# Three idle products in place of one between the first bias product and the first centring

## The diff under test

One entry of `WARM` goes from 1 to 3. It is used once, for the idle products between the one-column bias product and the wait for `w_p1`. The 8 entries otherwise stay.

```diff
-        WARM = (5, 1, 6, 3, 2, 6, 4, 3)
+        WARM = (5, 3, 6, 3, 2, 6, 4, 3)
```

## The computation

```python
def ln2d(x, g, b):
    mu = x.mean(axis=1, keepdims=True)
    var = x.var(axis=1, keepdims=True)
    return (x - mu) / jnp.sqrt(var + EPS_LN) * g[:, None, None] + b[:, None, None]
...
x = gelu(ln2d(conv1x1(inp, p1_w, p1_b), n1_g, n1_b))
x_cnn, attn_in = jnp.split(x, 2, axis=1)
x_cnn = gelu(dwconv3x3(x_cnn, dw_w, dw_b))
```

## Where the time went without the edit

| what | value |
|---|---|
| median of 3 runs | 77.06 us |
| the profiled execution: span of its slowest core | 74.8 us |
| spans of the 8 cores | 73.5 to 74.8 us |
| TensorE busy, VectorE busy, ScalarE busy, share of the span | 88%, 49%, 60% |
| chain that ended last: TensorE, ScalarE, VectorE, DMA | 57%, 21%, 9%, 5% |
| first convolution product (line 341) starts, core 7 | 12.87 us |
| first convolution product (line 341) starts, core 5 | 11.54 us |

### Its profile

How to read it: one execution, slowest core, us unless ns; L and a number is a source line. 1 busy time by engine, 2 the same in 40 slices (tenths; PEclk the granted TensorE clock), 3 DMA queues, 4 the chain that set the end, 5 groups by cost and what they waited for, 6 DMA issues and landing times.

```text
span 74.8 us, 1809 instructions; the slowest of 8 cores (73.5 to 74.8 us)
## 1 busy us (share of the span) xinstructions
PE 65.9 (88%) x760; PEld 40.6 (54%) x760; DVE 36.5 (49%) x104; ACT 44.9 (60%) x77; POOL 6.7 (9%) x16
## 2 busy tenths in 40 slices
PE   4999997999698997999999999999898899979640
PEld 4875785654396574745667256434243325468410
DVE  4320227436569240450996200570898995684130
ACT  3204597139694296447784653552979889437940
POOL 7100760570000000000000000000000000000000
PEclk9999999999999999999999999999999999999996
DMA  0789999300000000000000000000000000000002
GB/s 0 176 103 287 300 306 320 120 0 9 0 0 4 9 0 0 0 0 0 0 0 4 0 9 0 0 9 0 0 0 0 0 9 0 0 0 9 0 0 79
DMA packets 1400, 3.28 MB, mean 44 GB/s; under 512 B 288, under 2 KB 800, under 8 KB 1392
## 3 DMA queue, kind: packets, MB, share of 16 engines
q1 hardware_dynamic: 1248, 3.02, 14.3%
q10 hardware_dynamic: 144, 0.15, 0.6%
HBM read 3.02 MB, written 0.15 MB: 42 GB/s over the span
## 4 chain that ended last, share of the span: by engine, by line
PE 57%; ACT 21%; DVE 9%; DMA 5%; issue 2%; ACTq 1%; SPq 1%; DVEq 0%
PE ps L496 8%; PE ps L341 6%; DMA pack_x_sb<-pack_x 5%; PE ps L487 5%; PE ps L305 4%; PE ps L526 3%; PE ps L450 3%; PE ps L511 3%; PE ps L317 3%; ACT dt L737 3%; PE ps L505 2%; PE ps L586 2%; PE ps L477 2%; PE ps L398 2%; DVE d_plain L915 2%
## 5 line engine op out<-in xcount | busy, mean ns | idle before, releaser
L301 PE MATMUL ps<-idle 128*128 128x128 f32 x58 | 9.9, 317 | 1.0 <-DVE idle L797 1.0
L301 PEld LDWEIGHTS ps<-idle 128*128 128x128 f32 x58 | 8.7, 222 | 2.0 <-DVE idle L797 1.0
L496 PE MATMUL ps<-x_tok,pack_d_sb 64*64 64x288 f32 x96 | 7.0, 412 | 0.1
L341 PE MATMUL ps<-xa,pack_q_sb 128*32 128x288 f32 x48 | 6.4, 406 | 0.5 <-DVE xb L831 0.5
L341 PE MATMUL ps<-xb,pack_q_sb 128*32 128x288 f32 x48 | 6.4, 407 | 0.0
L964 DVE SCALAR_TENSOR_TENSOR yb<-xc,pack_c_sb,zs 128x576 f32<-128x576 f32 x4 | 3.2, 814 | 5.9 <-ACT xc L729 5.9
L305 PE MATMUL ps<-sq,mean 128*128 128x288 f32 x12 | 4.6, 506 | 0.6 <-ACT sq L705 0.5
L496 PEld LDWEIGHTS ps<-x_tok,pack_d_sb 64*64 64x64 f32 x96 | 3.2, 132 | 3.5 <-issue 2.2
L729 ACT ACTIVATE xc<-ps,pack_c_sb 128x576 f32<-128x576 f32 x4 | 3.0, 741 | 3.3 <-PE ps L496 3.3
L737 ACT ACTIVATE dt<-ps,pack_c_sb 128x576 f32<-128x576 f32 x4 | 2.7, 738 | 2.5 <-PE ps L511 2.5
L645 ACT ACTIVATE rs<-ps,pack_a_sb 128x288 f32<-128x288 f32 x6 | 3.0, 501 | 1.8 <-PE ps L305 1.8
(11 more groups left out here) (196 smaller groups left out, 133.1 us busy)
## 6 DMA issues: line engine op xcount, KB each, us to landing
pack_r_sb<-pack_r SPq DMA_DIRECT2D x1, 966.5 KB, 9.9
pack_d_sb<-pack_d SPq DMA_DIRECT2D x1, 544.0 KB, 10.8
pack_q_sb<-pack_q SPq DMA_DIRECT2D x1, 424.0 KB, 6.7
pack_c_sb<-pack_c SPq DMA_DIRECT2D x1, 373.5 KB, 11.3
pack_b_sb<-pack_b SPq DMA_DIRECT2D x1, 330.0 KB, 5.7
pack_x_sb<-pack_x ACTq DMA_DIRECT2D x1, 144.0 KB, 3.0
pack_x_sb<-pack_x SPq DMA_DIRECT2D x1, 144.0 KB, 3.6
out<-fin SPq DMA_DIRECT2D x2, 72.0 KB, 1.6
```

The source lines that it names most:

```text
L301: mm(ps[:, b, 0:P], idle[:], idle[:], start=True, stop=True)
L341: last = mm(bank(CONV_BANK[g], HALF, slice(C * t, C * (t + 1))), weights[:, k, a], (xb if a else xa)[:, HH * c + k:HH * (c + 1) + k, 0:G], ...
L496: last = mm(bank(2 * SLOT[d] + kind, HALF, part_rows(h)), w_conv[rows, k, block], window(d, k)[rows], start=(begins and k == 0), stop=(k = ...
```

## On the chip

Faster: a run takes 1.1% less time than it did.

The changed kernel took 76.41 us (median of 4 runs, 76.15 to 77.36), beside 77.63 us for the kernel before in the same comparison (4 runs, 76.96 to 81.17). The ratio to the kernel before is 0.9893, with a 95% interval of 0.9852 to 0.9933: faster, by about 1%. Timed again on another chip the ratio was 0.9949 (0.9911 to 0.9986).

The account below looks back on a forecast made before the run. The prediction took the chain through TensorE in the first 9 us, without slack, as the bound. Core 7's faster products outweigh its 0.65 us later start, so the slowest core goes from 74.8 to about 74.4: 76.7 us, between 76.1 and 77.8.

Parts of the forecast that it names:

- the case that the clock rises no earlier: Late cores before the centring: the speed-up comes no earlier, the 0.65 us later start stays, giving 77.6 us.
- What the start of the kernel gains or loses reaches the end in full: First 9 us, centring to convolution: TensorE's chain has no slack; core 5's convolution starts 1.33 us earlier, span 1.3 shorter.
- Each idle product costs 0.5 us: Two idle products added ahead of the centring: 0.5 us each, at the rate of five in 2.50 us.
- The pause before the centring puts off the clock: Core 7 stood still before the centring and sped up only near 8 us; core 5, without a gap, near 6.1.
- The price and the gain: Core 7: centring about 0.65 us later, against about 0.5 us saved on each of the two pairs of products.
- A core without a pause, core 5, loses 0.6 us and ends at 74.1: Core 5: centring at 5.2 instead of 4.18 us; only its second centring product gains, so about 0.6 us is lost.
- The late cores speed up near 6.2 us: Core 7's second centring product and both variances run fast; last root's wait ends some 0.4 us sooner, slowest core about 74.4.

## Review

### Why the prediction was right

The prediction said 76.7 us, between 76.1 and 77.8, down 0.36 us from 77.06. The first comparison gave 76.41 us and a ratio to the kernel before of 0.9893, a second on another chip 0.9949. The main cause is the one it named: the two idle products fill the pause in which TensorE stood still for `x`, so that its clock rises from 1.2 to 2.4 GHz before the end of the centring, by 6.71 us, on seven of eight cores in the profiled execution, where before it rose at 8.37 to 9.50 us on three of eight. Single-core spans of 74.5 us and more, the late cores, fell from 35% to 19% on one chip.

The size is less sure than the cause. On that chip, over all runs but one of 91.83 us, the median time went only from 76.79 to 76.62 us, less than the scatter between runs, because a single late core still sets the time of a run. And the range of the prediction also held the time before, 77.06 us, and the 77.6 us that it gave for the case that the clock rises no earlier. So the time alone does not show its mechanism; the experiments do.

Point by point:

- What the start of the kernel gains or loses reaches the end in full. That held. On core 0 the first convolution product moved from 12.89 to 12.27 us, by 0.62, and the span from 74.8 to 74.2.
- Each idle product costs 0.5 us. That was a little too much. Where TensorE did not wait, two more moved the centring from 4.18 to 5.04 us, 0.43 us each; the mean of the first five products, 2.50 us over 5, holds the last one's tail, which overlaps what follows.
- The pause before the centring puts off the clock. That was shown by experiment. With one idle product and the centring held back to 4.93 us by work on VectorE, with TensorE idle, the clock rose at 8.7 to 10.9 us on all cores and the kernel took 77.61 us, 0.7% more than before. With the centring at 5.04 us behind three idle products it is faster than before. On the three cores that reached 4.93 us the start is the same to 0.11 us, and only TensorE's work differs; their clock rose at 9.4 to 10.0 us and they ended at 75.0 to 75.1 us, against 73.5 to 74.2 us behind three idle products. The Trainium skill says in "TensorE: Matmul & The Clock Gate", section "Part 1: The HAM clock gate", that "the default state is throttled, and activity releases the throttle"; the trace agrees, with the variance pair at 2.18 us after the pause on core 0 before the change and at 1.24 us on five cores behind three idle products.
- The price and the gain, taken apart. With the centring reading zeros, so that no wait for `x` exists, three products were no faster than one, and by the medians slower by 0.42 us (77.04 against 76.62, with ratios to the kernel before of 1.0007 and 0.9956 whose intervals just overlap). With five products in the real kernel the time was 77.10 us against 76.63 with three. The change wins only where there is a pause, and pays for it on the other cores: on one chip the median core got longer, 73.80 to 74.10 us, while the slowest, which is what is timed, got shorter, 75.07 to 74.93 in the mean.
- A core without a pause, core 5, loses 0.6 us and ends at 74.1. This term was mis-sized, by the price above and by a clock that rose earlier than the 6.2 us assumed, at 5.45. Core 5 lost 0.4 us, to 73.9, and 0.26 us of its later centring came from the late landing of its weights (its bias product started at 3.59, before at 3.33 us). The other cores of this kind scatter: core 4 gained 0.1 us and core 2 lost 0.8.
- The late cores speed up near 6.2 us, which saves 0.5 us on the centring pair and on the variance pair of core 7, and the slowest core ends near 74.4. The direction held for cores 0, 3 and 7 (rise at 6.7, 5.6 and 5.6 us; 74.2, 74.0 and 73.8 us). On core 7 the saving was undersized: the pairs took 0.87 and 0.79 us less, and its first convolution product started 1.12 us sooner, not 0.4. The prediction also treated late as a property of these cores. In the profiled execution core 1 was late instead, rise at 9.7 us and 75.5 us in all, later than any core in the profiled execution of the kernel before. These two errors, a saving too small and a late core not foreseen, work against each other, and that the time came out within 0.3 us of the forecast is in part luck. What the prediction left out is a second pause, ahead of the bias product, when the weights land late; the added products stand behind it and can't fill it, and they make the core that it hits later. With the two products moved in front of the bias product, no core of the profiled execution rose after 7.2 us, one of 80 spans reached 74.5 us against 95 of 240 before on the same chip, and the kernel took 76.09 us, 0.9856 of the kernel before.

What stays open is why a late landing of the weights puts off the clock in some launches only: with three products cores 3 and 5, with the bias product at 3.59 us, rose at 5.6 and 5.5 us, while core 1, at 3.72 us, rose at 9.7. With the centring reading zeros and one idle product, a core whose bias product started at 3.63 us rose at 9.31 us although TensorE went from the idle product to the centring without a pause, so the pause for `x` is not the only thing that makes a core late.

### What to carry to other kernels

Idle products at the start of a kernel pay where they close a pause of TensorE before its clock has risen, and delay the start where there is none, here by 0.43 us each: look for each short wait of TensorE in that stretch, including those ahead of small preparatory products, and place the filler where it covers the waits without standing on the chain any longer than the data take to land. On several cores, judge it by the slowest core over many launches; here the median core got slower while late cores became rarer. Hold the start fixed and leave TensorE idle in one experiment, to tell filler from mere delay.

### What the runs showed of the hardware

A pause of 0.34 us before the centring (kernel before, core 0) went with a rise of the clock at 9.50 us, where cores without a pause rose at 6.1 to 7.2 us, 2.3 to 3.4 us sooner. A pause of 0.53 us, made by holding the centring back on VectorE, did the same: with the bias product at 3.33 to 3.34 us and the centring at 4.93 us, the clock rose at 9.36, 9.50 and 9.99 us on three cores.

The moment of the rise spreads much even with the same stream of products. With three idle products and the same starts at 3.62 and 5.04 us, cores 4 and 0 rose at 5.12 and 6.71 us, and their variance pairs took 1.24 and 1.50 us. The Trainium skill, "TensorE: Matmul & The Clock Gate", section "Part 1: The HAM clock gate", calls the warm-up "run-variable" in the number of slow products of one kernel; the trace agrees.

An early rise can be lost again. With the centring reading zeros and one idle product, core 6 rose at 4.42 us, ran ahead and then waited 1.5 us for the bias weights of the convolution. Timeline of TensorE there:

```profile
6.67 1.50 PE L301 MATMUL ps<-idle 128*128 128x128 f32 x12
9.68 1.75 PE L325 MATMUL ps<-pack_b_sb 73*128 73x288 f32 x6 [1.50 <-POOL pack_b_sb L1039]
11.23 1.47 PE L301 MATMUL ps<-idle 128*128 128x128 f32 x6
```

and the busy time by stretch on the same core (columns: stretch and its length, busy time and count of TensorE, its weight loads, VectorE, ScalarE, GpSimd, then granted clock, DMA share, GB/s):

```profile
10.00:11.00 1.00, 1.00 (x6) 0.77 (x5) 0.96 (x2) 0.51 (x1) 1.00 (x3) 1.00 0.96 283
11.30:12.30 1.00, 1.00 (x7) 1.00 (x5) 0.58 (x1) 0.00 (x0) 0.44 (x1) 0.50 0.94 319
12.30:13.30 1.00, 1.00 (x10) 0.49 (x13) 0.26 (x4) 0.00 (x0) 0.00 (x0) 0.50 0.93 321
13.30:14.30 1.00, 1.00 (x16) 0.41 (x11) 0.82 (x3) 0.00 (x0) 0.00 (x0) 0.50 0.59 236
```

The clock fell to 0.50 of full after that wait, though TensorE was busy again, and the first convolution products ran at half speed. The clock rose again at 14.66 us. The core ended at 75.5 us, the longest span of its execution. Such a wait does not always lose the clock: with the two added idle products ahead of the bias product, core 1 rose at 4.17 us, waited 1.16 us for the same weights and kept the full clock.
